# Attention and mixture-of-experts kernel on one core: masks of three score tiles and the second-layer bias of the experts written into PSUM by DVE, two weight roundings moved from ACT to POOL

## The chip, the cores and the metric

The kernel runs on one core of a Trainium2 chip. The metric is the device time of one execution in microseconds (us). Nothing runs on the other cores. The engines of the core are TensorE (PE, with its weight loads PEld), VectorE (DVE), ScalarE (ACT), GpSimd (POOL) and SyncE (SP), which here only issues transfers.

## The reference, cut to what matters

512 tokens of 128 features go through masked attention with 8 heads of 16 features against 512 neighbours, and then through a mixture of 8 experts of which each token uses 2. Both parts are added to their input.

```python
q = (h_target @ Wq.T + bq).reshape(Bt, H, DH)
k = (msg @ Wk.T + bk).reshape(Bt, Bn, H, DH)      # msg = h_neigh + E[edge_types]
scores = einsum('bhd,bnhd->bhn', q, k) / sqrt(DH)
mask = adjacency[:, None, :] == 0
attn = softmax(where(mask, -1e9, scores)); attn = where(mask, 0.0, attn)
x = x + einsum('bhn,bnhd->bhd', attn, v).reshape(Bt, d) @ Wo.T + bo
# experts
top_p, top_idx = top_k(softmax(xt @ Wr + br), 2); weights = top_p / top_p.sum()
xe = xn[None] * ln_g[:, None] + ln_b[:, None]      # xn: layer norm of xt
h = gelu(einsum('end,edh->enh', xe, W1) + b1)      # 8 experts, 128 -> 512
y = einsum('enh,ehd->end', h, W2) + b2             # 512 -> 128
out = x + sum over the two chosen experts of weight * y
```

All eight experts are computed for every token, and a weight of zero drops the six that a token does not use.

## The kernel before

The instruction streams of the five engines are written out by hand in one order each, with semaphores between them. The tokens form two halves of 256 (`TOK`), the heads two groups of four. A unit is one half with one group, so there are four.

**Attention.** For each unit `score(n)` makes 8 score tiles (128 tokens by 512 neighbours) in banks 0 and 1 (`S_BANK`), and DVE reduces each to its masked row maximum (`maximum`, one custom instruction of 128x512). `split_maxima` cuts the negated maxima into two rounded parts (two instructions of 128x8), PE transposes them (`transpose_maxima`), ACT copies them out and SP stores them by a transfer into two extra rows of `QA`. The second pass `transposed_scores(n)`, n = 0 to 31, makes neighbours by tokens: one matmul of the identity with the transposed mask, 512 columns, opens a bank of `X_BANK` (banks 2, 3, 4 in turn), and two matmuls of 256 columns add the scores less the maxima. ACT takes the exponential of 128x512 into `PT`, and after every four of them `weighted_values` runs 16 matmuls. `X_BANK` has three banks, so tile n waits for the exponential of tile n-3. The first pass of a later unit runs between the tiles of the second pass of an earlier one.

**Normalisation and output.** For each unit `transpose_output` on PE and `normalise` on DVE; for each half `transpose_normalised`, `project`, `second_norms`, `transpose_xn2`, `route`, `router`, `router_b`. All of them pass through bank 7 (`MISC`), whose next user on PE waits for its last reader. POOL computes the powers that `second_norms_b` and `router_b` need.

**Experts.** The loop over n = 0 to 63 is two halves of 8 experts (m = n // 4, 0 to 15) with 4 chunks of 128 hidden features. `hidden(n)` is three matmuls of 256 columns (the two rounded parts of the expert's input and of its first-layer weights), ACT takes the gelu into `hid`, and `expert_out(n-4)` runs two matmuls of 128 columns into bank 0 or 1 (by m). They wait for the addition of expert m-2 (`y_used`). `transpose_weights` and `output_bias` make, once for each half, the sum of the second-layer biases by the router's weights: PE transposes the weights to 8 rows, ACT copies them, PE multiplies them with `b2_sb`, and DVE's `start_sum` adds `x2` for the start of the sum `acc`. `add_expert(m)` is two instructions of 128x128, out of PSUM. `expert_in(m+3)` makes the input of a later expert in three instructions of 128x256.

**First-layer weights.** ACT rounds each expert's 128x512 weights (`w1_rounded`), experts 0 to 3 among the exponentials and 4 to 7 among the first gelus, and POOL subtracts (`w1_rest`, one 128x512 instruction for each expert).

## Time and profile before

| what | us |
|---|---|
| median of 3 runs (115.83 to 116.28) | 115.94 |
| the profiled execution, its own time | 116.45 |
| its span, first to last instruction | 114.6 |
| PE busy | 107.6 (94%) |
| DVE busy | 74.9 (65%) |
| ACT busy | 74.1 (65%) |
| POOL busy | 29.1 (25%) |

The profiled execution took 1.85 us more than its span, and 0.51 us more than the median. Times in the rows are counted from the start of the span. The attention fills it to about 55 us and the experts from there to the end. The chain of waits that ended last lies on PE for 83% of the span. A matmul's record is longer than the step to the next one, since matmuls overlap; the step is what it costs the engine.

### The profile page before, as it was taken

The page shows a single profiled execution, that of the slowest core. Times are in us where ns is not written, and L with a number is a line of the kernel's source. Part 1 is how long each engine was busy: PE and PEld are TensorE (multiplying, and loading weights), DVE is VectorE, ACT ScalarE, POOL GpSimd, SP SyncE. Part 2 cuts the span into 40 slices and gives each one's busy share as a digit, 9 for nine tenths or more (in the row PEclk, how much of TensorE's full clock was granted, in tenths as well). Part 3 has the DMA queues.
Part 4 walks back from the last instruction along what each step waited for, and adds up shares of the span by engine and source line. Part 5 has one row for each costly group of instructions (what it writes and reads, how often), then busy time and mean ns, then how long its engine had stood idle before and what let it go on. Part 6 is the DMA issues. An engine that isn't in the chain of part 4 may idle for free.

```text
span 114.6 us, 2414 instructions
## 1 busy us (share of the span) xinstructions
PE 107.6 (94%) x836; PEld 88.4 (77%) x836; DVE 74.9 (65%) x260; ACT 74.1 (65%) x157; POOL 29.1 (25%) x42
## 2 busy tenths in 40 slices
PE   5867999799999999999999999999999999999991
PEld 2434757467666667767799999999899999999991
DVE  5887799884376793258959577959966455662231
ACT  1437999575799588586897576556446565655630
POOL 5438970373041240040235047202000000000000
PEclk9999999976999999999999999999999999999999
DMA  2888893500500230600000000000000100000001
GB/s 45 230 285 215 176 373 137 170 21 23 163 3 0 84 108 0 181 5 6 0 0 0 0 6 3 0 0 0 6 0 3 46 6 0 0 0 0 0 6 46
DMA packets 8953, 6.71 MB, mean 59 GB/s; under 512 B 1046, under 2 KB 7374, under 8 KB 8942
## 3 DMA queue, kind: packets, MB, share of 16 engines
q1 hardware_dynamic: 7838, 5.96, 16.6%
q0 software_dynamic: 160, 0.14, 1.7%
q10 hardware_dynamic: 944, 0.46, 1.4%
q8 instruction: 7, 0.11, 0.4%
q14 instruction: 4, 0.03, 0.1%
HBM read 6.20 MB, written 0.26 MB: 56 GB/s over the span
## 4 chain that ended last, share of the span: by engine, by line
PE 83%; DVE 6%; DMA 3%; ACT 2%; issue 1%; SPq 1%; POOL 1%; DVEq 0%; ACTq 0%
PE bank L582 23%; PE bank L568 8%; PE bank L440 7%; PE bank L570 7%; PE bank L569 7%; PE bank L477 6%; PE bank L480 6%; PE bank L495 6%; DMA cols<-in_L_gnn_E_dram 3%; DVE junk L909 3%; PE bank L419 2%; PE bank L709 2%; PE bank L552 1%; PE bank L380 1%; PE bank L395 1%
## 5 line engine op out<-in xcount | busy, mean ns | idle before, releaser
L817 ACT ACTIVATE PT<-bank,cols 128x256 f32<-128x256 f32 x64 | 30.1, 476 | 19.0 <-PE bank L570 19.0
L582 PE MATMUL bank<-w_sb,PT 128*128 128x128 f32 x240 | 36.5, 275 | 0.0
L582 PEld LDWEIGHTS bank<-w_sb,PT 128*128 128x128 f32 x240 | 31.8, 191 | 0.0
L909 DVE CUSTOM_DVE_ANT_0 junk<-bank,maskb 128x512 bf16<-128x512 f32 x32 | 21.7, 690 | 7.0 <-PE bank L440 6.9
L568 PE MATMUL bank<-xe_part,w_part 128*128 128x256 f32 x64 | 23.3, 364 | 0.0
L768 ACT ACTIVATE PT<-bank 128x512 f32<-128x512 f32 x32 | 18.1, 595 | 4.5 <-PE bank L480 4.0
L1028 DVE SCALAR_TENSOR_TENSOR acc<-bank,wexp,acc 128x128 f32<-128x128 f32 x32 | 9.8, 345 | 14.8 <-PE bank L582 14.0
L480 PE MATMUL bank<-QA,KA 66*128 66x256 f32 x64 | 19.0, 390 | 0.0
L570 PE MATMUL bank<-xe_part,w_part 128*128 128x256 f32 x64 | 18.0, 282 | 0.0
L569 PE MATMUL bank<-xe_part,w_part 128*128 128x256 f32 x64 | 18.0, 282 | 0.0
L322 POOL TENSOR_TENSOR w_part<-w_sb,w_part 128x512 fp32r<-128x512 f32 x8 | 10.3, 1293 | 21.8 <-ACT w_part L776 21.8
L440 PE MATMUL bank<-KA,QA 66*128 66x512 f32 x32 | 14.1, 448 | 1.7 <-DVE mx L909 0.9
L480 PEld LDWEIGHTS bank<-QA,KA 66*128 66x128 f32 x64 | 13.1, 204 | 1.1
L568 PEld LDWEIGHTS bank<-xe_part,w_part 128*128 128x128 f32 x64 | 12.2, 191 | 0.9 <-issue 0.4
L477 PE MATMUL bank<-maskT,identb 128*128 128x512 bf16 x32 | 12.9, 403 | 0.0
L569 PEld LDWEIGHTS bank<-xe_part,w_part 128*128 128x128 f32 x64 | 12.3, 192 | 0.0
L570 PEld LDWEIGHTS bank<-xe_part,w_part 128*128 128x128 f32 x64 | 12.1, 189 | 0.0
L440 PEld LDWEIGHTS bank<-KA,QA 66*128 66x128 f32 x32 | 6.3, 197 | 4.0 <-DVE mx L909 1.3
L1013 DVE TENSOR_TENSOR xe_part<-xe,xe_part 128x256 fp32r<-128x256 f32 x16 | 8.9, 553 | 0.5
L495 PE MATMUL bank<-PT,Va 128*32 128x256 f32 x128 | 8.6, 385 | 0.0
L738 ACT ACTIVATE QA<-bank 64x256 fp32r<-64x256 f32 x16 | 6.0, 375 | 3.5 <-PE bank L419 3.3
L477 PEld LDWEIGHTS bank<-maskT,identb 128*128 128x128 bf16 x32 | 3.3, 104 | 5.3 <-issue 3.5
(139 smaller groups left out, 135.4 us busy)
## 6 DMA issues: line engine op xcount, KB each, us to landing
w_sb<-in_L_ffn_W_dram SPq DMA_DIRECT2D x16, 256.0 KB, 5.1
adj_sb<-in_adj_dram SPq DMA_DIRECT2D x2, 512.0 KB, 5.6
hn_sb<-in_L_gnn_h_neigh_dram ACTq DMA_DIRECT2D x1, 256.0 KB, 3.9
x_sb<-in_x_dram SPq DMA_DIRECT2D x1, 128.0 KB, 3.1
x_sb<-in_x_dram ACTq DMA_DIRECT2D x1, 128.0 KB, 4.0
out_dram<-acc SPq DMA_DIRECT2D x1, 128.0 KB, 1.8
out_dram<-acc SPq DMA_DIRECT2D x2, 64.0 KB, 1.5
bv_bc<-in_L_gnn_bv_dram POOLq DMA_DIRECT2D x1, 64.0 KB, 4.1
```

Source lines behind the costliest of these rows:

```text
L322: pool.tensor_tensor(w1_part[:, e, 1, :], w1_sb[:, e, :], w1_part[:, e, 0, :].bitcast(F32), ALU.subtract).then_inc(w1part_ready, 1)
L440: pe.matmul(bank[S_BANK[n % 2]][:], QA[:, G * g + j, t * P:(t + 1) * P], KA[:, G * g + j, :], start=True, stop=True).then_inc(s_done, 1)
L477: pe.matmul(b[:], identb[:], maskT[:, 2 * ip:2 * ip + 2, half * TOK:(half + 1) * TOK], start=True, stop=False)
L480: last = pe.matmul(b[:, k * TOK:(k + 1) * TOK], KA[:, head, i * P:(i + 1) * P], QA[:, head, half * TOK:(half + 1) * TOK], start=False, sto ...
L495: last = pe.matmul(bank[O_BANK[u % 2]][HEAD_ROWS * j:HEAD_ROWS * (j + 1), 0:TOK], Va[:, i, G * g + j, :], PT[:, (G * q + j) % NP_RING, k * ...
L568: pe.matmul(b[:, 0:TOK], w[:, 0, :], xe_part[:, z, 0, :], start=True, stop=False)
L569: pe.matmul(b[:, 0:TOK], w[:, 0, :], xe_part[:, z, 1, :], start=False, stop=False)
L570: pe.matmul(b[:, 0:TOK], w[:, 1, :], xe_part[:, z, 0, :], start=False, stop=True).then_inc(f1_done, 1)
L582: last = pe.matmul(bank[S_BANK[m % 2]][:, t * P:(t + 1) * P], hid[:, n % NH_RING, t * P:(t + 1) * P], w2_sb[:, e, c, :], start=(c == 0 and ...
L768: act.activation(PT[:, n % NP_RING, :], bank[X_BANK[n % len(X_BANK)]][:], ACT.Exp).then_inc(exp_done, 1)
L817: act.activation(hid[:, n % NH_RING, :], bank[X_BANK[(NU * NX_U + n) % len(X_BANK)]][:, 0:TOK], ACT.Gelu, bias=cols[:, C_B1 + n % HALF_E:C ...
L909: dve.tensor_tensor_reduce(out=junk[:, n % 2, :], in0=bank[S_BANK[n % 2]][:], in1=maskb[:, unit[u][0] * HT + t, :], scale=1.0, scalar=-3e3 ...
```

## The change

**Masks of three tiles.** For n = 22, 23 and 24 the identity matmul with the mask is left out. DVE copies the mask (bf16, 128x512) into the bank instead (`seed_masks`), and the two score matmuls add to it. DVE's three copies stand between `normalise(1)` and `second_norms(0)`.

**Bias of the second layer.** `transpose_weights`, ACT's copies of their result, `output_bias` and the second `start_sum` are gone. The eight bias rows arrive spread over all 128 partitions (`b2_bc`, which reuses the memory of the first half of the adjacency), by one transfer of SP that stands behind the maxima of the second unit. The first expert's bias is added by the new `start_sum()`, two instructions of 128x128. For each later expert `seed_bias(m)` writes the bias into the PSUM bank before the matmuls of `expert_out`, one copy of 128x256 (two of 128x128 for the last), and it stands right behind `add_expert(m-2)`. The first matmul of an expert now waits for `y_seeded` where it waited for `y_used`. Expert 8 starts from `x2`.

**First-layer weights.** POOL rounds the weights of experts 4 and 5 itself, in the order 0, 4, 1, 5, 2, 3 during the attention. ACT rounds 6 and 7 behind gelus 6 and 10.

**Order.** `transpose_xn2(0)` and `route(0)` stand one tile later, `transpose_output(2)` behind hidden 3 (was 2), `transpose_output(3)` behind hidden 8 (was 5). On DVE `add_expert(0)` and `seed_bias(2)` stand ahead of `normalise(3)`, and `router_b(1)` stands behind `add_expert(4)` and `seed_bias(6)`, no longer ahead of `add_expert(4)`.

```diff
+    W1_BY_POOL = (4, 5)
+    W1_ORDER = (0, 4, 1, 5, 2, 3, 6, 7)
...
+                    if u == 1:
+                        sp.wait_ge(maskb_ready, HT)
+                        sp.dma_start(adj_sb[:, 0:HT, :].bitcast(F32).rearrange("p t n -> p (t n)"),
+                                     b2.rearrange("e d -> (e d)").partition_broadcast(P)).then_inc(in_b2, 16)
...
             def w1_rest(e):
-                pool.wait_ge(w1hi_ready, e + 1)
+                if e in W1_BY_POOL:
+                    pool.wait_ge(in_w1[e], 16)
+                    step(pool.tensor_scalar(w1_part[:, e, 0, :], w1_sb[:, e, :], 1.0, None, ALU.mult))
+                else:
+                    pool.wait_ge(w1hi_ready, W1_BY_ACT.index(e) + 1)
...
+                if n in SEEDED:
+                    pe.wait_ge(seeded, SEEDED.index(n) + 1)
+                else:
+                    pe.matmul(b[:], identb[:], maskT[:, 2 * ip:2 * ip + 2, half * TOK:(half + 1) * TOK], start=True, stop=False)
...
-                    if m >= 2:
-                        pe.wait_ge(y_used, m - 1)
+                    if m == 0:
+                        pe.wait_ge(nmaxT_ready, len(maxima_of))
+                        pe.wait_ge(s_used, NU * NS_U)
+                    else:
+                        pe.wait_ge(y_seeded, m)
...
-                if n == 26:
+                if n == 27:
                     transpose_xn2(0)
-                if n == 28:
+                if n == 29:
                     route(0)
...
-                if n == 2:
+                if n == 3:
                     transpose_output(2)
-                if n == 5:
+                if n == 8:
                     transpose_output(3)
-                if n == 7:
-                    transpose_weights(0)
-                if n == 9:
-                    output_bias(0)
...
-                if n == 27:
-                    transpose_weights(1)
-                if n == 29:
-                    output_bias(1)
...
+            def seed_masks(n):
+                u, r = n // NX_U, n % NX_U
+                half, ip = unit[u][0], r // G
+                dve.wait_ge(maskT_ready, half + 1)
+                dve.wait_ge(exp_done, n - len(X_BANK) + 1)
+                dve.tensor_copy(bank[X_BANK[n % len(X_BANK)]][:].rearrange("p (i t) -> p i t", i=2),
+                                maskT[:, 2 * ip:2 * ip + 2, half * TOK:(half + 1) * TOK]).then_inc(seeded, 1)
...
+            def seed_bias(m):
+                e = m % NE
+                if m == 1:
+                    dve.wait_ge(in_b2, 16)
+                if m == LAST:
+                    dve.wait_ge(o_ready, NU)
+                    for k in range(HT):
+                        last = dve.tensor_copy(product(m, k), b2_bc[:, e, :])
+                else:
+                    last = dve.tensor_copy(bank[S_BANK[m % 2]][:, 0:TOK].rearrange("p (t d) -> p t d", t=HT),
+                                           b2_bc[:, e, :].unsqueeze(1).broadcast_to([P, HT, D]))
+                last.then_inc(y_seeded, 1)
```

Three places of the engines' orders, before and after. A row is the line, the operation, what it writes and reads, and the waits; lines of the changed kernel have numbers of their own.

PE around tiles 22 to 24, `project(0)` among them, in the kernel before:

```order
L477 MATMUL bank3<-maskT,identb 128x512 [waits exp_done]
L480 MATMUL bank3<-QA,KA 128x256 x2
L519 MATMUL bank7<-wT,o_natT 128x128 [waits onatT_ready]
...
L477 MATMUL bank4<-maskT,identb 128x512 [waits exp_done]
L480 MATMUL bank4<-QA,KA 128x256 x2
L477 MATMUL bank2<-maskT,identb 128x512 [waits exp_done,nmax_in]
L480 MATMUL bank2<-QA,KA 128x256 x2
```

The same place in the changed kernel, the second matmul of each pair left out:

```order
L497 MATMUL bank3<-QA,KA 128x256 [waits seeded,exp_done]
...
L537 MATMUL bank7<-wT,o_natT 128x128 [waits onatT_ready]
...
L497 MATMUL bank4<-QA,KA 128x256 [waits seeded,exp_done]
...
L497 MATMUL bank2<-QA,KA 128x256 [waits seeded,exp_done,nmax_in]
...
L494 MATMUL bank3<-maskT,identb 128x512 [waits exp_done]
```

The three mask matmuls are gone, and each tile waits for DVE's copy.

DVE behind the router of the second half, from the input of expert 7 to the addition of expert 5, in the kernel before (L1010 to L1013 is `expert_in`, L985 to L993 `router_b`, L1028 `add_expert`):

```order
L1013 TENSOR_TENSOR xe_part<-xe,xe_part 128x256 [waits dve_step]
L985 TENSOR_SCALAR dgap<-egap 128x2 [waits egap_ready]
...
L993 TENSOR_TENSOR wexp<-wfirst,wsecond 128x16 [waits dve_step]
L1028 SCALAR_TENSOR_TENSOR acc<-bank0,wexp,acc 128x128 [waits f2_done]
...
L1010 TENSOR_SCALAR xe<-xn2T,cols 128x256 [waits xn2T_ready,f1_done,cols_ready,y_used]
...
L1028 SCALAR_TENSOR_TENSOR acc<-bank1,wexp,acc 128x128 [waits f2_done]
```

The same place in the changed kernel (L1002 to L1005, L984 to L992, L1043, and L1024 is `seed_bias`):

```order
L1005 TENSOR_TENSOR xe_part<-xe,xe_part 128x256 [waits dve_step]
L1043 SCALAR_TENSOR_TENSOR acc<-bank0,wexp,acc 128x128 [waits f2_done]
...
L1024 COPY bank0<-adj_sb 128x256 [waits y_used]
L984 TENSOR_SCALAR dgap<-egap 128x2 [waits egap_ready]
...
L992 TENSOR_TENSOR wexp<-wfirst,wsecond 128x16 [waits dve_step]
L1002 TENSOR_SCALAR xe<-xn2T,cols 128x256 [waits f1_done,xn2T_ready,cols_ready]
...
L1043 SCALAR_TENSOR_TENSOR acc<-bank1,wexp,acc 128x128 [waits f2_done]
...
L1024 COPY bank1<-adj_sb 128x256 [waits y_used]
```

The addition moved ahead of `router_b`, and a copy of the bias stands behind each addition.

POOL during the attention, in the kernel before (L317 makes `xb`, L322 is the subtraction of `w1_rest`, L331 the powers of the second norms):

```order
L317 TENSOR_TENSOR xb<-x_sb,bo_bc 128x128 [waits in_bias_bc]
L317 TENSOR_TENSOR xb<-x_sb,bo_bc 128x128 x3
L322 TENSOR_TENSOR w_part<-w_sb,w_part 128x512 [waits w1hi_ready] x4
L331 TENSOR_TENSOR rvw<-vw,half_pow 128x2 [waits vw_ready]
L331 TENSOR_TENSOR rvw<-vw,half_pow 128x2
```

The same place in the changed kernel:

```order
L336 TENSOR_TENSOR w_part<-w_sb,w_part 128x512 [waits w1hi_ready]
L333 TENSOR_SCALAR w_part<-w_sb 128x512 [waits in_w1_4]
L336 TENSOR_TENSOR w_part<-w_sb,w_part 128x512 [waits pool_step]
L336 TENSOR_TENSOR w_part<-w_sb,w_part 128x512 [waits w1hi_ready]
L333 TENSOR_SCALAR w_part<-w_sb 128x512 [waits in_w1_5]
L336 TENSOR_TENSOR w_part<-w_sb,w_part 128x512 [waits pool_step]
L336 TENSOR_TENSOR w_part<-w_sb,w_part 128x512 [waits w1hi_ready] x2
```

Two roundings and two subtractions come in between the four subtractions, and they wait for nothing that comes later than the weights.

## Rows read from the trace of the kernel before

**Rows 1.** The page: line engine op, tiles, count | busy us, mean ns | idle before.

```profile
L909 DVE CUSTOM_DVE_ANT_0 junk<-bank,maskb 128x512 bf16<-128x512 f32 x32 | 21.7, 690 | 7.0 <-PE bank L440 6.9
```

**Rows 2.** Busy time in stretches: from:to, length, us busy of each engine, clock, DMA.

```profile
22.00:24.00 2.00, 1.48 (x8) 0.96 (x8) 1.75 (x7) 0.42 (x2) 2.00 (x3) 1.00 0.58 172
24.00:28.00 4.00, 4.00 (x15) 2.93 (x16) 2.50 (x9) 2.81 (x7) 2.18 (x4) 0.57 0.02 6
70.00:80.00 10.00, 10.00 (x90) 10.00 (x88) 8.13 (x39) 5.76 (x13) 2.94 (x4) 1.00 0.00 1
```

**Rows 3.** The chain that ended last, in the attention: start us, us, what.

```profile
35.67 0.23 PE bank L477
35.91 0.24 PE bank L480 x2
```

**Rows 4.** The timeline of DVE, attention: start us, us, engine line, tiles [idle before].

```profile
45.07 0.35 DVE L931 TENSOR_TENSOR o_nat<-bank,rden 128x64 f32<-128x64 f32 x2
47.96 0.42 DVE L938 TENSOR_TENSOR x<-bank,xb 128x256 f32<-128x256 f32 x1 [2.54 <-PE bank L519]
50.30 0.60 DVE L956 TENSOR_SCALAR xn<-x,mv,rvw 128x128 f32<-128x128 f32 x2 [0.84 <-POOL rvw L331]
```

**Rows 5.** The chain that ended last, in the experts: PE's `expert_out` matmuls.

```profile
61.33 0.45 PE bank L582 x4
62.35 0.44 PE bank L582 x4
63.16 0.44 PE bank L582 x4
...
64.80 0.44 PE bank L582 x4
...
78.99 0.44 PE bank L582 x4
...
81.07 0.51 PE bank L582 x4
81.94 0.44 PE bank L582 x4
...
83.56 0.45 PE bank L582 x4
```

**Rows 6.** The timeline of ACT and PE at the first gelus.

```profile
57.13 0.84 ACT L817 ACTIVATE PT<-bank,cols 128x256 f32<-128x256 f32 x2
...
57.39 0.38 PE L504 MATMUL bank<-ident,O_sb 128*128 128x128 f32 x2
...
57.66 0.39 PE L568 MATMUL bank<-xe_part,w_part 128*128 128x256 f32 x1
```

**Rows 7.** The timeline of DVE, router and additions of the second half.

```profile
76.26 0.36 DVE L969 SCALAR_TENSOR_TENSOR logits<-bank,sdb,br_bc 128x8 f32<-128x8 f32 x2 [1.27 <-PE bank L536]
...
80.19 0.60 DVE L1028 SCALAR_TENSOR_TENSOR acc<-bank,wexp,acc 128x128 f32<-128x128 f32 x2
```

**Rows 8.** The timeline of POOL, and of DVE and PE beside it.

```profile
12.53 3.85 POOL L308 TENSOR_SCALAR maskb<-adj_sb 128x512 bf16<-128x512 int32 x2
15.12 0.16 DVE L919 SCALAR_TENSOR_TENSOR nmax_part<-mx,nmax_part 128x4 fp32r<-128x4 f32 x1
23.21 1.70 POOL L317 TENSOR_TENSOR xb<-x_sb,bo_bc 128x128 f32<-128x128 f32 x4
24.52 0.41 DVE L918 TENSOR_SCALAR nmax_part<-mx 128x8 fp32r<-128x8 f32 x1
32.92 1.28 POOL L322 TENSOR_TENSOR w_part<-w_sb,w_part 128x512 fp32r<-128x512 f32 x1 [6.09 <-ACT w_part L776]
34.85 0.17 DVE L919 SCALAR_TENSOR_TENSOR nmax_part<-mx,nmax_part 128x8 fp32r<-128x8 f32 x1
36.21 0.38 PE L450 MATMUL bank<-ident,nmax_part 128*8 128x128 f32 x2
61.69 1.52 DVE L1013 TENSOR_TENSOR xe_part<-xe,xe_part 128x256 fp32r<-128x256 f32 x1
```

More of the change, by code:

```diff
@@ L62, in gnn_ffn_kernel @@
     HALF_E = NE * FC
+    W1_BY_POOL = (4, 5)
+    W1_ORDER = (0, 4, 1, 5, 2, 3, 6, 7)
+    W1_BY_ACT = [e for e in W1_ORDER if e not in W1_BY_POOL]
     LAST = NHALF * NE - 1
@@ L334, in _ @@
                 if half == 0:
-                    for e in range(NE // 2, NE):
+                    for e in W1_ORDER[6:]:
                         w1_rest(e)
@@ L476, in transposed_scores @@
                 b = bank[X_BANK[n % len(X_BANK)]]
-                pe.matmul(b[:], identb[:], maskT[:, 2 * ip:2 * ip + 2, half * TOK:(half + 1) * TOK], start=True, stop=False)
+                if n in SEEDED:
+                    pe.wait_ge(seeded, SEEDED.index(n) + 1)
+                else:
+                    pe.matmul(b[:], identb[:], maskT[:, 2 * ip:2 * ip + 2, half * TOK:(half + 1) * TOK], start=True, stop=False)
                 for k in range(2):
@@ L480, in transposed_scores @@
                     last = pe.matmul(b[:, k * TOK:(k + 1) * TOK], KA[:, head, i * P:(i + 1) * P],
-                                     QA[:, head, half * TOK:(half + 1) * TOK], start=False, stop=(k == 1))
+                                     QA[:, head, half * TOK:(half + 1) * TOK], start=False, stop=(k == 1),
+                                     skip_group_check=n in SEEDED)
                 last.then_inc(st_done, 1)
@@ L539, in route @@
                 misc_uses.append((logits_used, half + 1))
-            def transpose_weights(half):
-                pe.wait_ge(wexp_ready, half + 1)
-                misc_free()
-                for t in range(HT):
-                    last = pe.transpose(bank[MISC][0:NE, t * P:(t + 1) * P], wexp[:, half * HT + t, :], ident[:])
-                last.then_inc(wexpT_done, 1)
-                misc_uses.append((wexpT_ready, half + 1))
-            def output_bias(half):
-                misc_free()
-                for t in range(HT):
-                    last = pe.matmul(bank[MISC][:, t * P:(t + 1) * P], wexpT[:, half, t * P:(t + 1) * P], b2_sb[:],
-                                     start=True, stop=True)
-                last.then_inc(b2_done, 1)
-                misc_uses.append((acc0_ready, half + 1))
             def hidden(n):
@@ L820, in _ @@
                     output(NU - 1)
[L821 to L824 removed]
+                if n % FC == 2 and FC < n < FC * 3:
+                    w1_rounded(W1_BY_ACT[3 + n // FC])
                 if n == 12:
@@ L1013, in expert_in, with start_sum @@
                 dve.tensor_tensor(xe_part[:, z, 1, :], xe[:, z, :], xe_part[:, z, 0, :].bitcast(F32), ALU.subtract).then_inc(xe_ready, 1)
+            def start_sum():
+                dve.wait_ge(in_b2, 16)
+                dve.wait_ge(wexp_ready, 1)
+                for t in range(HT):
+                    last = dve.scalar_tensor_tensor(out=acc[:, 1, t, :], in0=b2_bc[:, 0, :], scalar=wexp[:, t, 0:1],
+                                                    in1=x2[:, t, :], op0=ALU.mult, op1=ALU.add)
+                last.then_inc(acc0_ready, 1)
+            def seed_bias(m):
+                e = m % NE
+                if m == 1:
+                    dve.wait_ge(in_b2, 16)
+                if m == LAST:
[6 more added lines that the diff above has]
+                last.then_inc(y_seeded, 1)
             def product(m, k):
@@ L1021, in add_expert @@
                     dve.wait_ge(wexp_ready, half + 1)
+                    if half == 0:
+                        dve.wait_ge(acc0_ready, 1)
                 if m < LAST:
@@ L1028, in add_expert @@
                     last = dve.scalar_tensor_tensor(out=acc[:, e % 2, t, :], in0=product(m, k),
-                                                    scalar=wexp[:, t, e:e + 1], in1=acc[:, 1 - e % 2, t, :],
+                                                    scalar=wexp[:, t, e:e + 1],
+                                                    in1=x2[:, t, :] if m == NE else acc[:, 1 - e % 2, t, :],
                                                     op0=ALU.mult, op1=ALU.add)
@@ L1055, in _ @@
             normalise(2)
+            start_sum()
+            expert_in(NXE_RING)
+            add_expert(0)
+            seed_bias(2)
             normalise(3)
-            expert_in(NXE_RING)
-            start_sum(0)
-            for m in range(NHALF * NE):
-                if 0 < m < NHALF * NE - NXE_RING:
+            for m in range(1, NHALF * NE):
+                if m < NHALF * NE - NXE_RING:
                     expert_in(m + NXE_RING)
+                add_expert(m)
+                if m + 2 <= LAST:
+                    seed_bias(m + 2)
                 if m == 4:
                     router_b(1)
-                add_expert(m)
                 if m == 1:
```

48 lines of the change are left out of this document (20 added, 28 removed).

## The prediction

> **What bounds the kernel now.** I read the chain that ended last first: it lies on PE for 83% of the span. Next the busy time in stretches: in 70 to 80 us PE is busy for 10.00 of 10.00 us at the full clock, DVE for 8.13, ACT for 5.76 [rows 2]. So every matmul that goes is worth its step, as long as DVE, which takes over the work, keeps up. Then the steps themselves, in the chain. In the experts one round (a hidden chunk and an output chunk) takes 0.81 us, 62.35 to 63.16 [rows 5]; the rounds that hold something else stand out as longer. Last the timelines of DVE, ACT and POOL around each place where the change sets a new wait.
>
> **The masks of tiles 22 to 24.** In the chain one mask matmul of 512 columns takes 0.23 us and the two score matmuls 0.24 together [rows 3]. Three go: 3 x 0.23 = 0.70 us (0.69, rounded up for the steps of 0.24). Is it passed on? Tile n must wait for DVE's copy. The copy is 512 elements per partition at the pace of DVE's 512-element maximum, 0.69 us [rows 1]; the nearest lower row is 256 elements from PSUM in 0.42 us [rows 4], so 0.4 to 0.7 us each, and I take 0.69. DVE ends `normalise(1)` at 45.42 (45.07 + 0.35) and idles 2.54 us until the projection, whose reader starts at 47.96 [rows 4]. Three copies fill 2.07 us of it: they end near 46.15, 46.85 and 47.55. Tile 22 and the projection lie on PE ahead of the projection's reader: with 0.47 for the tile (0.23 + 0.24) and 0.44 for four matmuls of 128 columns [rows 3, 5], the tile starts near 47.0, so its copy is there. Without its mask, tile 23 follows the projection near 47.6, and tile 24 a quarter of a microsecond later, near 47.8. Each copy is in time, the last with 0.2 to 0.3 us to spare. Since only tile 22 stands ahead of the projection, its reader comes 0.23 us earlier, at 47.73, some 0.2 us behind the last copy, and `xn` ends 0.23 us earlier, at 50.67 instead of 50.90 (50.30 + 0.60) [rows 4]. Left at its old place, `transpose_xn2(0)` would hold PE there and give only 0.23 us on. It moves behind tile 27, a step of 0.47 us (0.23 + 0.24), so PE asks for `xn` at about 0.47 - 0.70 = 0.23 us against before, just when it comes. So the whole 0.70 us goes on. The move of `route(0)` follows it and costs nothing: DVE reads the logits only behind two expert inputs.
>
> **The bias of the second layer.** What goes from PE, by the chain's steps less 0.81 for each round [rows 5]: the first transposition of the weights 62.35 - 61.33 - 0.81 = 0.21; the first bias matmuls 64.80 - 63.16 - 0.81 = 0.83; the second transposition 81.07 - 78.99 - 2 x 0.81 = 0.46, of which half was a wait for `wexp` behind `router_b(1)`; the output chunk behind it 81.94 - 81.07 - 0.81 = 0.06, a wait for `add_expert(4)`; the second bias matmuls 83.56 - 81.94 - 0.81 = 0.81. Sum 2.37 us. ACT's two copies and POOL's and ACT's changed share go too, but PE does not wait for them there: no term.
>
> **What DVE adds.** A bias copy of 256 elements per partition is priced by the 256-element addition out of PSUM, 0.42 us [rows 4], with 0.04 between: 0.46 for each expert. Where both rounds and DVE are steady, an expert gives PE 4 x 0.81 = 3.24 us, and DVE about 1.2 for the input, 0.64 for the addition (0.60 + 0.04) [rows 7] and 0.46: 2.3, and the copy has nearly four rounds after the addition. It hides there. The tight place is the second half's router. `router(1)` starts at 76.26 after an idle 1.27 us [rows 7], which absorbs the copies before it. From there to the start of `add_expert(4)` at 80.19 are 3.93 us, with the input of expert 7 and `router_b` in them. Now the addition and its copy (0.64 + 0.46) come before `router_b`; behind it come the next input (1.2), `add_expert(5)` (0.64) and its copy (0.46). The copy for expert 7 ends at 76.26 + 3.93 + 1.10 + 2.30 = 83.6. PE asks for it two experts' worth on: the output chunk at 78.99 plus 6 x 0.80 = 83.8 in the chain, 0.15 earlier by the matmul's first start, so 83.65. That is even: I take a wait of 0.1 us, between 0 and 0.5. The copy for expert 6 ends at 79.8 and is asked for at 80.4.
>
> **A step that loses its cover.** `transpose_output(2)` at 57.39 ran while PE waited for the first gelu (57.13, 0.84 for two) before hidden 3 at 57.66 [rows 6]. Hidden 3 still waits for that gelu; behind it the transposition costs its step, the 0.21 us of the other transpositions, I take 0.22. `transpose_output(3)` was uncovered before and stays so: nothing.
>
> **The transfer of the bias.** It stands on SP behind the second unit's maxima and ahead of two weight transfers, which are needed by the experts some 30 us later; the maxima themselves are issued before it, the next ones about 10 us after. No term. DVE first asks for it near 43.3.
>
> **Sum.** 0.70 + 2.37 - 0.22 - 0.10 = 2.75 us off. The profiled execution of 116.45 becomes 113.70, its span of 114.6 becomes 111.85; the median of 115.94, 0.51 below it, becomes 113.2.
>
> **Rival 1: POOL holds DVE in the attention.** POOL now works from 34.20 (32.92 + 1.28) on, first the rounding and then the subtraction of expert 5, where it idled. The maxima of the third unit are cut by DVE at 34.65 and 34.85, and PE transposes them at 36.21 [rows 8]. For: a DVE instruction can stand still behind POOL. The subtraction of an input took 1.52 us instead of 0.42 behind a POOL subtraction, and the same cut of the maxima 0.41 instead of 0.17 until POOL's last addition of 23.21 to 24.91 ended [rows 8]. Against: beside POOL's only long single-input operation, 12.53 to 16.38, the second cut took its 0.16 us [rows 8]. The rounding is single-input too. Its length lies between half of the two-input 1.28 and the 1.93 of that row (3.85 / 2). If it holds the first cut and the subtraction the second one, the cuts end at 34.20 + (0.65 to 1.93) + 1.28 + 0.2, 36.3 to 37.6, and PE waits 0.1 to 1.4 us: 113.3 to 114.6, at a middle length of 1.28 some 113.9. If only the first cut is held, it ends by 36.2 and costs nothing. The Trainium skill ("SBUF — State Buffer", Who interferes with whom) says that a DVE instruction with two SBUF inputs and a GpSimd one that reads SBUF block each other for the whole instruction. By that rule this rival would be the forecast; the row of 0.16 us is against it, those of 1.52 and 0.41 for it.
>
> **Rival 2: DVE late in the second half's router.** A bias copy at the 0.69 of the large maximum, or one input held once more behind a POOL subtraction as at 61.69, 1.1 us [rows 8]. Four copies lie between the second norms and 83.6, so 4 x 0.27 + 0.1 = 1.2 us: 114.3.
>
> **Rival 3: slower than before.** The wait of rival 1 at its longest, 1.4 us near 36.2, and PE's clock falls behind it. This happened once: in 22 to 24 PE was busy for 1.48 of 2.00 us, and in the 4 us behind it the granted clock was 0.57, a mean between 2.4 and 1.2 GHz [rows 2], a loss of 4 x 0.43 = 1.7 us. Then 115.94 - 2.75 + 1.4 + 1.7 = 116.3. It decides from a wait of 1.05 us on, and only if the clock does fall.
>
> **Rival 4: the masks give nothing.** The exponentials, not PE, set the pace in tiles 22 to 31, and the 0.70 us turns into waits: 113.9. Against: in the chain PE follows on PE in the attention, not on ACT [rows 3].
>
> **How the numbers follow.** Forecast 0.52, rival 1 0.24, rival 2 0.10, rival 4 0.07, rival 3 0.03, and 0.04 for more gain than summed (no wait, no lost cover: 115.94 - 3.07 = 112.9, and small waits that go). The range 112.7 to 114.6 holds all but rival 3 and half of the other tails. A difference of 0.5%, 0.6 us, is about what a measurement of this kernel can tell from no change. Only rival 3 and what I have overlooked end above 115.36: faster 0.92, same 0.04, slower 0.04.
>
> **What would show it.** Masks: the copies 0.4 to 0.7 us each, all before 47.8, and the first hidden chunk 0.70 us earlier than in the trace before. Bias: steps of 0.81 through rounds 7 to 31 but for the transpositions, projection and router; a copy of 0.42 us behind each addition; PE's wait for expert 7's output under 0.2 us. Rival 1: the cuts of the third unit longer than 0.17 us and PE idle ahead of their transposition. Rival 3: a second stretch with a clock under 1. The prediction is wrong if the gain is under 2 us with the cuts untouched, or if the copies take more than 0.7 us.

## The result, and the profile after

| | before | changed |
|---|---|---|
| median of 4 runs on one chip | 115.88 us (115.59 to 116.28) | 112.37 us (112.04 to 112.65) |
| ratio | | 0.9693, 95% interval 0.9654 to 0.9733 |
| profiled execution, its span | 116.45 us, 114.6 us | 112.30 us, 110.5 us |

The page of the changed kernel, busy time by engine:

```profile
PE 103.4 (94%) x821; PEld 85.2 (77%) x821; DVE 79.7 (72%) x279; ACT 72.3 (65%) x153; POOL 31.3 (28%) x43
```

PE was busy for 107.6 us before and DVE for 74.9, so PE lost 4.2 us of busy time and DVE gained 4.8. The change takes 3.5 us off where 2.75 was forecast, and 112.37 lies 0.33 us under the low end of the range (112.7). The sign holds, and so do the main steps of the mechanism. About half of the 0.8 us between the forecast of 113.2 and 112.37 isn't in the change but in the time that I started from.

Busy time in stretches, changed kernel (columns as in [rows 2]):

```profile
22.00:24.00 2.00, 1.56 (x8) 0.95 (x7) 1.84 (x6) 0.26 (x2) 1.75 (x3) 1.00 0.58 173
24.00:28.00 4.00, 3.77 (x30) 2.73 (x33) 3.71 (x11) 3.81 (x10) 3.26 (x5) 1.00 0.03 6
70.00:80.00 10.00, 10.00 (x90) 10.00 (x89) 8.95 (x40) 6.04 (x13) 0.76 (x1) 1.00 0.01 2
```

Against [rows 2], DVE's busy time in 70 to 80 us rose from 8.13 to 8.95 and PE stays without a gap: DVE took the work over. But the second line differs for no reason that the change gives. The granted clock in 24 to 28 us was 0.57 in the profiled execution before and is 1.00 here. So the two profiles can't be subtracted; the first experiment below is about that.

The chain that ended last, changed kernel, around tiles 22 to 26 (start us, us, what). L494 is the mask matmul, L497 the scores, L537 the projection, L513 the weighted sums, L546 `transpose_xn2(0)`:

```profile
45.78 0.44 PE bank L497 x2
46.22 0.44 PE bank L537 x4
46.66 0.47 PE bank L497 x4
47.14 0.23 PE bank L494
...
48.66 0.32 PE bank L494
48.98 0.23 PE bank L497 x2
49.22 0.23 PE bank L494
49.45 0.24 PE bank L497 x2
49.69 0.33 PE bank L546
```

The timeline of DVE over the same time. L918 are the three mask copies:

```profile
43.94 0.35 DVE L930 TENSOR_TENSOR o_nat<-bank,rden 128x64 f32<-128x64 f32 x2
44.21 1.87 DVE L918 CAST bank<-maskT 128x512 f32<-128x512 bf16 x3
46.70 0.42 DVE L937 TENSOR_TENSOR x<-bank,xb 128x256 f32<-128x256 f32 x1 [0.63 <-PE bank L537]
...
49.04 0.60 DVE L955 TENSOR_SCALAR xn<-x,mv,rvw 128x128 f32<-128x128 f32 x2 [0.83 <-POOL rvw L345]
```

The three copies take 1.87 us together, 0.62 for each (their records overlap; one alone is 0.68 to 0.69 long), out of the idle 2.54 us of [rows 4]; 0.63 is left. `xn` ends at 49.64 and PE asks for it at 49.69, directly behind tile 27's scores. No wait was made here.

The second half's router on DVE, with the additions (L1043) and the copies behind them, where [rows 7] stood before:

```profile
73.56 0.36 DVE L968 SCALAR_TENSOR_TENSOR logits<-bank,sdb,br_bc 128x8 f32<-128x8 f32 x2 [0.47 <-PE bank L554]
...
75.90 0.60 DVE L1043 SCALAR_TENSOR_TENSOR acc<-bank,wexp,acc 128x128 f32<-128x128 f32 x2
76.53 0.43 DVE L1024 COPY bank<-adj_sb 128x256 f32<-128x256 f32 x1
...
79.26 0.43 DVE L1005 TENSOR_TENSOR xe_part<-xe,xe_part 128x256 fp32r<-128x256 f32 x1
79.60 0.60 DVE L1043 SCALAR_TENSOR_TENSOR acc<-bank,wexp,acc 128x128 f32<-128x128 f32 x2
80.24 0.43 DVE L1024 COPY bank<-adj_sb 128x256 f32<-128x256 f32 x1
```

The chain there, where [rows 5] stood; L585 is `expert_out`:

```profile
77.91 0.44 PE bank L585 x4
...
78.71 0.44 PE bank L585 x4
...
79.51 0.44 PE bank L585 x4
...
80.31 0.44 PE bank L585 x4
...
81.11 0.44 PE bank L585 x4
```

The rounds shown are 0.80 us each: no bias matmul, no transposition of weights, and the copy that ends at 80.67 is in time.

POOL and DVE at the third unit's maxima (timelines), where [rows 8] stood. L333 is the new rounding, L336 a subtraction, L909 and L910 the two cuts:

```profile
24.82 0.41 DVE L909 TENSOR_SCALAR nmax_part<-mx 128x8 fp32r<-128x8 f32 x1
...
33.03 1.48 POOL L333 TENSOR_SCALAR w_part<-w_sb 128x512 fp32r<-128x512 f32 x1
33.51 0.17 DVE L909 TENSOR_SCALAR nmax_part<-mx 128x8 fp32r<-128x8 f32 x1
33.72 0.17 DVE L910 SCALAR_TENSOR_TENSOR nmax_part<-mx,nmax_part 128x8 fp32r<-128x8 f32 x1
34.60 2.54 POOL L336 TENSOR_TENSOR w_part<-w_sb,w_part 128x512 fp32r<-128x512 f32 x2
```

Both cuts ran their 0.17 us in the middle of POOL's rounding. Rival 1 did not come about.

### The profile page after: what moved, and what is told of

The parts are those of the page before. It is cut to its first block, busy times and chain, and to the rows that moved or that the text cites. A ratio compares the mean times of both kernels' runs of the same rounds, so it can differ in the third digit from the quotient of the medians.

```text
span 110.5 us, 2391 instructions
## 1 busy us (share of the span) xinstructions
PE 103.4 (94%) x821; PEld 85.2 (77%) x821; DVE 79.7 (72%) x279; ACT 72.3 (65%) x153; POOL 31.3 (28%) x43
## 3 DMA queue, kind: packets, MB, share of 16 engines
HBM read 6.72 MB, written 0.26 MB: 63 GB/s over the span
## 4 chain that ended last, share of the span: by engine, by line
PE 77%; DMA 8%; ACT 6%; SPq 4%; DVE 2%; issue 1%
PE bank L585 24%; PE bank L497 7%; PE bank L570 7%; PE bank L494 7%; PE bank L571 7%; PE bank L572 7%; PE bank L513 6%; DMA KA<-minus_ones 5%; PE bank L454 5%; DMA QA<-nmaxT 2%; PE bank L704 2%; ACT KA L733 2%; PE bank L433 1%; ACT QA L733 1%; DVE junk L900 1%; ACT L812 1%
## 5 line engine op out<-in xcount | busy, mean ns | idle before, releaser
L585 PE MATMUL bank<-w_sb,PT 128*128 128x128 f32 x240 | 36.4, 274 | 0.0
L585 PEld LDWEIGHTS bank<-w_sb,PT 128*128 128x128 f32 x240 | 31.8, 190 | 0.0
L570 PE MATMUL bank<-xe_part,w_part 128*128 128x256 f32 x64 | 23.2, 363 | 0.1
L497 PE MATMUL bank<-QA,KA 66*128 66x256 f32 x64 | 17.7, 371 | 0.0
L1043 DVE SCALAR_TENSOR_TENSOR acc<-bank,wexp,acc 128x128 f32<-128x128 f32 x30 | 9.2, 346 | 10.4 <-PE bank L585 9.5
L454 PE MATMUL bank<-KA,QA 66*128 66x512 f32 x32 | 13.5, 432 | 1.7 <-DVE mx L900 0.9
L336 POOL TENSOR_TENSOR w_part<-w_sb,w_part 128x512 fp32r<-128x512 f32 x8 | 10.2, 1284 | 12.6 <-ACT w_part L771 12.4
L497 PEld LDWEIGHTS bank<-QA,KA 66*128 66x128 f32 x64 | 12.2, 195 | 1.2 <-issue 0.4
L570 PEld LDWEIGHTS bank<-xe_part,w_part 128*128 128x128 f32 x64 | 12.3, 192 | 0.8 <-issue 0.4
L494 PE MATMUL bank<-maskT,identb 128*128 128x512 bf16 x29 | 11.3, 388 | 0.2 <-DMA QA<-nmaxT 0.2
L513 PE MATMUL bank<-PT,Va 128*32 128x256 f32 x128 | 8.6, 385 | 0.0
L1005 DVE TENSOR_TENSOR xe_part<-xe,xe_part 128x256 fp32r<-128x256 f32 x16 | 6.8, 426 | 0.5
L1002 DVE TENSOR_SCALAR xe<-xn2T,cols 128x256 f32<-128x256 f32 x16 | 6.5, 408 | 0.8 <-ACT xn2T L775 0.8
```

What stands on the lines that cost most here:

```text
L336: pool.tensor_tensor(w1_part[:, e, 1, :], w1_sb[:, e, :], w1_part[:, e, 0, :].bitcast(F32), ALU.subtract).then_inc(w1part_ready, 1)
L454: pe.matmul(bank[S_BANK[n % 2]][:], QA[:, G * g + j, t * P:(t + 1) * P], KA[:, G * g + j, :], start=True, stop=True).then_inc(s_done, 1)
L494: pe.matmul(b[:], identb[:], maskT[:, 2 * ip:2 * ip + 2, half * TOK:(half + 1) * TOK], start=True, stop=False)
L497: last = pe.matmul(b[:, k * TOK:(k + 1) * TOK], KA[:, head, i * P:(i + 1) * P], QA[:, head, half * TOK:(half + 1) * TOK], start=False, sto ...
L513: last = pe.matmul(bank[O_BANK[u % 2]][HEAD_ROWS * j:HEAD_ROWS * (j + 1), 0:TOK], Va[:, i, G * g + j, :], PT[:, (G * q + j) % NP_RING, k * ...
L570: pe.matmul(b[:, 0:TOK], w[:, 0, :], xe_part[:, z, 0, :], start=True, stop=False)
```

## The experiments

Twelve kernels, four to a chip, each beside the kernel before. "At full clock" means executions whose mean granted clock was 0.998 or more; those at low clock had 0.985 or less.

**1. Where the two kernels part.** Two runs settle it: the changed kernel again (its profile had the low clock in 24 to 28 us, as the one before had) and the kernel before again (its profile was at full clock, as the changed one's).

> The changed kernel once more, in more rounds, for the size of the gain and for the granted clock of each execution, of both kernels. Theory (clock): the edits take 2.9 us of work from the chain, and the rest of the measured 3.5 us is a stretch of low clock near 24 to 28 us that the kernel before has and the changed one has not. Then executions of the kernel before differ in clock as they differ in time (0.985 in those near 116), the changed ones stand at 1.0, and the gain is 3.3 to 3.7 us. Rival (edits): the edits are worth 3.5 us by themselves, and the clock is the same in both on average.

> The kernel before, unchanged, for a profile to set beside that of the changed kernel. Theory 1: the change is worth 2.9 us (masks 0.59, bias 2.42, less 0.13 of cover), and the rest of the measured 3.5 us is that the three executions shown at first were slower than the kernel usually is: its median here is 115.3 to 115.9, and an execution with TensorE at full granted clock throughout has a span near 113.6. Theory 2: the change is worth the whole 3.5 us and one step of it is still unseen: at full clock the starts of TensorE's matmuls lie 3.5 us apart at the end of the two kernels, with a step outside attention, the second router and the experts.

Measured: changed 112.45 us, ratio 0.973 (0.9702 to 0.9757); before once more 115.94 us over 10 runs, ratio to itself 1.0018 (0.9975 to 1.0062). The theory on record for the first of the two missed: the gain was 3.1 us and not 3.3 to 3.7, and the changed kernel has the stretch at low clock too, in one of its seven executions here.

Busy time in stretches, kernel before, second profile (in the second profile of the changed kernel the row of 24 to 28 us shows 0.57):

```profile
22.00:24.00 2.00, 1.35 (x7) 0.70 (x6) 2.00 (x8) 0.87 (x2) 0.99 (x1) 1.00 0.80 238
24.00:28.00 4.00, 3.76 (x23) 2.61 (x21) 3.56 (x11) 3.24 (x8) 3.25 (x6) 1.00 0.02 4
```

PE's timeline of the second profile of the kernel before (L358 transpositions of the neighbours' features, L495 weighted sums, L568 the first matmul of a hidden chunk):

```profile
4.70 1.09 PE L358 MATMUL bank<-ident,hn_sb 128*128 128x128 f32 x4
...
45.48 1.07 PE L495 MATMUL bank<-PT,Va 128*32 128x256 f32 x16
...
57.29 0.39 PE L568 MATMUL bank<-xe_part,w_part 128*128 128x256 f32 x1
57.75 0.35 PE L568 MATMUL bank<-xe_part,w_part 128*128 128x256 f32 x1
...
83.36 0.36 PE L568 MATMUL bank<-xe_part,w_part 128*128 128x256 f32 x1
```

And of the first profile of the changed kernel (L372, L513 and L570 are the same matmuls, L522 is `transpose_output(2)`):

```profile
4.72 0.63 PE L372 MATMUL bank<-ident,hn_sb 128*128 128x128 f32 x4 [0.34 <-DMA hn_sb<-in_L_gnn_h_neigh_dram]
...
44.71 1.07 PE L513 MATMUL bank<-PT,Va 128*32 128x256 f32 x16
...
55.93 0.38 PE L570 MATMUL bank<-xe_part,w_part 128*128 128x256 f32 x1
...
56.39 0.38 PE L522 MATMUL bank<-ident,O_sb 128*128 128x128 f32 x2
...
56.53 0.36 PE L570 MATMUL bank<-xe_part,w_part 128*128 128x256 f32 x1
...
79.71 0.36 PE L570 MATMUL bank<-xe_part,w_part 128*128 128x256 f32 x1
```

Subtracting start from start gives how far ahead the changed kernel is at each place. The same was done for the two profiles at low clock, the first of the kernel before and the second of the changed one. In these the weighted sums start at 45.85 and 45.80, hidden 3 at 57.66 [rows 6] and 57.02, and chunk 31 at 83.77 and 80.86. The line of the kernel before, then the two of the changed one:

```profile
83.77 0.36 PE L568 MATMUL bank<-xe_part,w_part 128*128 128x256 f32 x1
```

```profile
57.02 0.39 PE L570 MATMUL bank<-xe_part,w_part 128*128 128x256 f32 x1
...
80.86 0.36 PE L570 MATMUL bank<-xe_part,w_part 128*128 128x256 f32 x1
```

| place | both at full clock | both at low clock | the step |
|---|---|---|---|
| weighted sums ahead of the masks | 0.77 | 0.05 | ahead of the change, see below |
| hidden 3 | 1.36 | 0.64 | masks 0.59 |
| hidden 4 | 1.22 | 0.51 | lost cover -0.14, -0.13 |
| hidden chunk 31 (83.36 before) | 3.65 | 2.91 | bias 2.43, 2.40 |
| last hidden chunk | 3.86 | 2.91 | second half's rounds 0.21, 0.00 |

So the steps that the edits touch are worth 0.59 - 0.14 + 2.43 = 2.88 us at full clock and 2.86 at low clock. Within the bias part the steps before and after subtract to 0.23 and 0.81 at the first transposition and bias, 0.48, 0.07 and 0.81 at the second (the remaining 0.03 are small shifts).

The first row of the table isn't the change's. The first transpositions start at the same time (4.70 and 4.72 us), so the inputs weren't late. But they step 0.21 us each in the second profile of the kernel before and 0.11 in the first of the changed one, with a granted clock of 1.00 in both. At the next projection (6.72 and 6.29 us) that has made 0.43 of the 0.77; the rest comes in bit by bit up to 19.6 us. Either pace turns up in either kernel: the first profile of the kernel before has 0.12, the third of the changed one 0.22.

The last row is a term that the prediction doesn't have. From hidden 31 to 63 the kernel before takes 25.81 us in its second profile, where every other round is 0.812 and not 0.80 us long, and 25.81 again in its profile of experiment 6, on another chip. It takes 25.60 in its first profile, and so do all eleven profiles of the changed kernel and of the variants made from it. Such executions of the kernel before thus carry 0.2 us more, in rounds that the change leaves as they are on PE. What makes them longer no run shows.

Theory 1 on the kernel before came out in its terms, not in all of its numbers: the median here was 115.94 (at full clock 115.72), and the full-clock profile had a span of 114.4 us where 113.6 was expected. Over all executions of the kernel before on three chips (55; the four of the first result, whose clocks weren't recorded, are not among them) the median is 115.58; over all of the changed kernel (17, the first four among them) it is 112.53. At full clock it is 115.51 (43) against 112.45 (14). That is 3.07 us, with median spans of 113.6 and 110.7; the steps above come to 2.88, and to 3.09 in executions that have the longer rounds. The executions at low clock are near 116.7 (12 of the 55, the longest 121.47) and 113.9 (3 of the 17), some 1.2 to 1.5 us longer in both kernels.

The median of 115.94 from which the prediction set out stood 0.36 us above the 115.58. The low clock doesn't explain that: the twelve executions at low clock took 116.36 us or more, and the three behind that median took 115.83, 115.94 and 116.28. Six of the 43 at full clock took 115.83 or more as well. By their times the three belong to these, and what lengthened them is open.

**2. The masks alone.** Without the three copies, the mask matmuls back on PE:

```diff
-        SEEDED = (22, 23, 24)
+        SEEDED = ()
...
-            seed_masks(22)
-            seed_masks(23)
-            seed_masks(24)
```

> The changed kernel with the masks of tiles 22 to 24 by matmuls again. Theory: 0.6 us slower than the changed kernel (its trace shows tiles 22 to 24 shorter by 0.58 us: 0.12 for tile 22, 0.23 for each of the other two), clock 1.0 as in the changed kernel. If the rival is right that the edits carry more than their steps, it is slower by 1 us or more at the same clock.

Measured: 113.03 us, 0.58 above the changed kernel on the same chip, ratio to before 0.9782 (0.9748 to 0.9816). It agrees with the 0.59 of the traces and is 0.12 less than the 0.70 forecast. The chain above shows where it is lost. A mask matmul behind the weighted sums takes 0.32 us (48.66), one behind other scores 0.23. Tile 22's pair of scores, which now stands behind the weighted sums itself, takes 0.44, where a pair behind its mask takes 0.24. I read this as the first score matmul's weight load, which the mask had hidden; no run takes the load apart. Tile 22 therefore saves 0.32 + 0.24 - 0.44 = 0.12 us, tiles 23 and 24 their 0.23 each, in sum 0.58.

**3. The weights rounded by ACT.** POOL's share of the first-layer weights undone:

```diff
-    W1_BY_POOL = (4, 5)
-    W1_ORDER = (0, 4, 1, 5, 2, 3, 6, 7)
+    W1_BY_POOL = ()
+    W1_ORDER = (0, 1, 2, 3, 4, 5, 6, 7)
...
```

ACT rounds experts 4 to 7 behind gelus 2, 6, 10 and 14 again, and POOL subtracts four experts in the attention and four after it, as in the kernel before.

> The changed kernel with all first-layer weights rounded by ACT again, in the order of the kernel before. The prediction gave this part no term. If it is right, the time is that of the changed kernel within 0.3 us, as long as the clock is the same. If POOL's work in the attention has anything to do with the low clock, the stretch of 0.5 to 0.6 near 24 to 28 us comes back and the time grows by 1.4 us. If a subtraction of POOL again holds an input of DVE (1.5 us instead of 0.42), PE still does not wait for it.

Measured: 112.62 us, ratio 0.9732 (0.9702 to 0.9762), against 112.45 and 0.973 for the changed kernel. At full clock it is 112.61 against 112.37, within the spread of either; and from 7.4 us to the end PE's matmuls start within 0.04 us of those in the changed kernel's third profile. Who rounds these weights makes no difference for PE.

**4. The bias alone** (the edits of 2 and 3 together):

> The bias part of the change alone, with the order that goes with it: masks by matmuls, all roundings by ACT, as in the kernel before. Theory (steps add up): of the 3.0 to 3.1 us the masks carry 0.6 and the weights nothing, so this is 2.4 to 2.6 us faster than the kernel before at the same clock, near 113.0. Rival: POOL's roundings are worth 0.2 us or more, since ACT was late somewhere; then it lies at 113.2 or above.

Measured: 113.25 us, ratio 0.9768 (0.9717 to 0.9819). At full clock it is 113.22 against 115.55 for the kernel before on that chip: 2.3 us, and the traces give 2.43 - 0.14 = 2.29. The median of 113.25 lies where the rival was put (113.2 or above), but experiment 3 leaves nothing for the roundings to carry. The two parts add up, to the 2.9 us of the steps.

**5. What holds DVE's cut.** Two more subtractions on POOL ahead of the cuts, so that the cuts meet a two-input operation and not the rounding:

```diff
+                for _ in range(2 if e == 1 else 0):
+                    step(pool.tensor_tensor(w1_part[:, e, 1, :], w1_sb[:, e, :], w1_part[:, e, 0, :].bitcast(F32), ALU.subtract))
```

> The changed kernel with expert 1's subtraction on POOL done three times in a row, so that POOL runs two-input subtractions, and not the rounding, when DVE cuts the maxima of the third unit near 33.5 us. Theory (two-input operations of POOL hold DVE, its single-input ones don't): the first cut takes 0.4 to 1.2 us instead of 0.17, the second perhaps as long as a whole subtraction (1.3 us), and PE waits up to 0.8 us for the maxima: 112.4 to 113.2. Rival (nothing on POOL holds these two small instructions): 0.17 us each, as beside the rounding, and the same time.

The timeline of POOL, DVE and PE in this kernel (L337 and L338 subtractions, L911 and L912 the cuts, L466 the transposition of the maxima):

```profile
32.07 2.64 POOL L337 TENSOR_TENSOR w_part<-w_sb,w_part 128x512 fp32r<-128x512 f32 x2 [1.70 <-ACT w_part L773]
33.81 0.94 DVE L911 TENSOR_SCALAR nmax_part<-mx 128x8 fp32r<-128x8 f32 x1
34.78 0.17 DVE L912 SCALAR_TENSOR_TENSOR nmax_part<-mx,nmax_part 128x8 fp32r<-128x8 f32 x1
34.79 1.30 POOL L338 TENSOR_TENSOR w_part<-w_sb,w_part 128x512 fp32r<-128x512 f32 x1
...
35.38 0.38 PE L466 MATMUL bank<-ident,nmax_part 128*8 128x128 f32 x2
```

Here the first cut takes 0.94 us and ends at 34.75, when POOL's subtractions have ended (34.71). The second starts at 34.78, 0.01 us ahead of POOL's next subtraction, and takes its 0.17 beside it; the 1.3 us that the theory allowed it did not come. PE's transposition still starts without a wait: one held cut is covered, as the prediction said, and two would be needed for the loss. The median is 113.63 us, ratio 0.9826 (0.9755 to 0.9897), but of its four executions two were at low clock; the other two had spans of 110.9 on average, near the 110.7 of the changed kernel, and times 2.15 us above their spans.

**6. Filling PE's gaps in 22 to 24 us.** In both kernels, up to two matmuls of 512 columns on idle data ahead of three scores:

```diff
+                for _ in range({13: 1, 14: 2, 16: 1}.get(n, 0)):
+                    misc_free()
+                    pe.matmul(bank[MISC][:], warm[:, 0:P], warm[:], start=True, stop=True)
```

> The kernel before with four dummy matmuls of 512 columns (0.22 us each) where PE waits ahead of score tiles 13, 14 and 16, between 21 and 24 us. They compute nothing that is used. Theory (clock): the clock stays at 1.0 through 24 to 28 us, and the time falls by 0.6 to 1.4 us against the kernel before although PE has more to do. Rival (edits): the clock of that stretch costs nothing that PE's later waits would not have cost anyway, and the time is the same or up to 0.5 us longer.

> The changed kernel with four extra 512-column matmuls on idle data ahead of scores 13, 14 and 16, where TensorE has gaps between 22 and 24 us. In the kernel before, the same filling changed nothing in the median (ratio 0.9995), and none of its 12 executions had a stretch at half the granted clock behind the gaps. Theory 1, the stretch at half clock follows on a thinly used TensorE at 22 to 24 us and costs some 1.0 us when it comes: no execution here is near 113.5, and the median is that of the changed kernel less 0.0 to 0.1 us. Theory 2, it comes by chance, whatever TensorE did before: one execution in five is 1.0 us longer than the others as well.

Busy time in stretches of the kernel before with the filling:

```profile
22.00:24.00 2.00, 1.95 (x9) 0.84 (x9) 2.00 (x8) 0.83 (x2) 1.02 (x1) 1.00 0.77 230
24.00:28.00 4.00, 3.77 (x24) 2.61 (x22) 3.54 (x11) 3.25 (x8) 3.21 (x6) 1.00 0.01 4
```

Measured: 115.45 us before with filling (ratio 0.9995, 0.9967 to 1.0023), 112.50 for the changed kernel with it (0.972, 0.966 to 0.9779) against 112.59 at full clock without. The extra matmuls, four of some 0.22 us, cost nothing measurable: PE waits there for DVE's maxima. The forecast for the kernel before, 0.6 to 1.4 us less, missed; it took the stretch at low clock for a part of every execution. None of the 18 executions with filling was at low clock, against 15 of 72 of the two kernels without it. If the filling changed nothing, 18 without a single one would come in 1.5 cases of 100 (57/72 to the 18th power, with the 15 of 72 taken as the true share), and in 2.5 of 100 if the 15 are dealt out over all 90. That speaks for the theory that the filling keeps the clock up, which is thereby made likely and not more. Four profiles have the stretch. In three (the first of the kernel before, the second of the changed one, the four masks of experiment 7) PE was busy for 1.48, 1.51 and 1.46 of 2.00 us in 22 to 24; in the fourth (the earlier transposition of experiment 7) it was busy for 0.99 of 2.00 in 20 to 22, and the clock was low in 26 to 30. PE's busy time in 22 to 24 us alone doesn't tell what comes: it was 1.35 in the second profile of the kernel before, whose clock held, and 1.48 in the first, whose clock fell.

**7. Three tries at more.** `transpose_output(2)` one iteration earlier, behind hidden 2 instead of behind hidden 3:

```diff
-                if n == 3:
+                if n == 2:
                     transpose_output(2)
```

> The changed kernel with the transposition of the third unit's output behind hidden 2 again, where PE waits for the first gelu. Theory (lost cover): hidden 4 comes 0.13 to 0.15 us earlier in the trace, and the rest with it: 112.3. Rival: nothing moves, since the first output chunks wait for the gelus anyway.

Two more masks by DVE, tiles 20 and 30:

```diff
-        SEEDED = (22, 23, 24)
+        SEEDED = (20, 22, 23, 24, 30)
+            seed_masks(20)
             seed_bias(1)
...
             second_norms_b(0)
+            seed_masks(30)
```

> The changed kernel with two more masks by DVE: tile 20, ahead of the bias copy for expert 1, and tile 30, ahead of the first expert input. Both places are idle on DVE in the changed kernel (1.03 us before 43.50, 0.81 us before 50.75). Theory: a mask behind another tile is worth 0.23 us, one behind the weighted sums 0.12 us, since the first score matmul then shows its weight load. Tiles 20 and 30: the first follows transpositions, the second weighted sums, so 0.35 us in all, 112.1. Rival: DVE comes late with them, and the gain is zero or a loss of up to 0.5 us, seen as a wait of PE ahead of these tiles.

The earlier transposition together with tile 30's mask, and the changed kernel a third time beside it:

> The changed kernel with the transposition of the third attention output moved one iteration forward in the expert loop's beginning, and tile 30's mask copied by VectorE too. By the traces of the two edits alone: the mask saves 0.13 us (its pair of matmuls takes 0.24 less a weight load that then shows), the moved transposition saves 0.0 to 0.1. Theory 1, both stand on the path: 0.1 to 0.2 us below the changed kernel of this batch. Theory 2, the time outside the span or a later wait gives it back: within 0.1 us of it.

> The changed kernel, unchanged, as the measure for the two before it and, with the kernel before on the same chip, for the size of the gain. Theory 1 (the gain is 2.9 us between executions at full granted clock): ratio 0.973 to 0.976. Theory 2 (the gain is 3.5 us): 0.969 to 0.970.

| kernel | median us | ratio to before (95%) | at full clock: us, span |
|---|---|---|---|
| transposition earlier | 112.70 | 0.9705 (0.9653 to 0.9757) | 112.46, 110.7 |
| five masks | 113.34 | 0.9784 (0.9726 to 0.9842) | 113.13, 110.65 |
| both, four masks | 113.13 | 0.9734 (0.9667 to 0.9801) | 112.82, 110.7 |
| changed, third time | 112.93 | 0.9771 (0.9702 to 0.984) | 112.59, 110.75 |

None is better than the changed kernel, and its third ratio, 0.9771, is outside the 0.973 to 0.976 of its theory, with two of six executions at low clock (at full clock 112.59 against 115.42 on that chip is 0.9755). With the earlier transposition the step from hidden 3 to hidden 4 is 0.46 us again and no longer 0.60, in both profiles that have it. So the lost 0.14 comes back on PE, as expected, but the medians don't tell it from nothing. PE's timeline with five masks tells why a mask more brings little (L529 is the transposition of the normalised output):

```profile
43.52 0.48 PE L497 MATMUL bank<-QA,KA 66*128 66x256 f32 x2
43.85 0.39 PE L494 MATMUL bank<-maskT,identb 128*128 128x512 bf16 x1
43.88 0.59 PE L497 MATMUL bank<-QA,KA 66*128 66x256 f32 x2
44.65 0.44 PE L529 MATMUL bank<-ident,o_nat 128*128 128x128 f32 x2 [0.18 <-DVE o_nat L930]
```

Tile 20 alone saves 0.13 us as tile 22 does (its pair steps 0.33 where mask and pair took 0.46 to 0.47), and then PE waits 0.18 for `o_nat`. Between the start and the end of a span the kernels with four or five masks are no longer than the changed one, but their times lie 2.1 and 2.5 us above their spans, the changed kernel's 1.74 to 1.85. The masks aren't needed for that: the kernel of experiment 5, with two more subtractions on POOL, lies 2.15 us above. What lies in that time no profile shows; it stays open.

## Why the prediction was wrong, point by point

- **The base.** This is the step that failed: "the median of 115.94 ... becomes 113.2". I took the median of three executions as the kernel's time and wrote a range around the sum only. Over 55 executions it is 115.58, and from there the forecast 2.75 gives 112.83. At full clock, where all four of the first changed executions were, it is 115.51, 0.43 less than 115.94. Of the 0.8 us between 113.2 and 112.37, these 0.4 are the base's, 0.13 the sum's terms and 0.2 the longer rounds below. The rest, under 0.1, is that the first four changed executions (112.04 to 112.65) were a little under the full-clock median of 112.45. That 115.94 was high is shown; why the three were slow stays open. The low clock of 24 to 28 us, which the prediction used as a price in rival 3, comes in about one of five executions of either kernel. It lengthened the profiled execution, 116.45, but not these three.
- **The rounds of the second half**, no term, 0.2 measured between profiles at full clock. The prediction took 0.81 for every round of the kernel before and let only the rounds with something else in them shrink. In two of its three profiles the kernel before lost 0.21 us over hidden 31 to 63, and in none of the changed kernel's. How many of its executions do isn't known.
- **The masks**, 0.70 forecast, 0.59 measured. That three go and are passed on held, as did the times of the copies (0.62 each, 0.68 to 0.69 for one alone, within 0.4 to 0.7) and the move of `transpose_xn2(0)`. The term was mis-sized at tile 22: "3 x 0.23" took each tile's mask for the same step, where the one behind the weighted sums, removed, gave 0.12.
- **The bias**, 2.37 forecast, 2.43 and 2.40 measured. Each of the five steps read from [rows 5] came off within 0.03. The copy is 0.42 to 0.43 us where the 256-element addition's 0.42 was taken for it.
- **The lost cover**, 0.22 forecast, 0.14 measured. Hidden 3 to hidden 4 was 57.75 - 57.29 = 0.46 us before and is 0.60 now. A hidden chunk alone takes 0.36 (0.80 less the 0.44 of `expert_out`), so 0.10 of idle lay behind hidden 3 as well, and it took a part of the transposition. The prediction called it all uncovered.
- **DVE late for expert 7**, 0.10 forecast, 0 measured. From the router's start to the end of the copy I summed 3.93 + 1.10 + 2.30 = 7.33 us; it was 73.56 to 80.67, 7.11. PE asks for that bank near 80.96 (the output chunk at 81.11 less the 0.15 by which its first matmul starts ahead), so 0.3 us are to spare.
- **Sum**: 2.88 measured, 2.75 forecast. The errors of -0.11, +0.06, +0.08 and +0.10 add up to the 0.13. That it is so near is in part luck: the masks' shortfall hides nearly half of the +0.24 of the other three.
- **Rival 1**, given 0.24, fell. With the rounding's measured 1.48 us its sum would have come to 34.20 + 1.48 + 1.28 + 0.2 = 37.16 against 36.21, a wait of 0.95 us. But the cuts weren't held: both ran 0.17 us within the rounding, while behind POOL's two-input additions and subtractions the same cut takes 0.41 us (24.82) and, in experiment 5, 0.94. The Trainium skill ("SBUF — State Buffer", Who interferes with whom) says that a DVE instruction with two SBUF inputs contends with any GpSimd one that reads SBUF, and that a `tensor_scalar` in a two-port mode can too. The traces agree where POOL has two inputs, and differ where it has one: the second cut reads two SBUF tiles and ran through beside a rounding that reads one. The measurement decides: here only POOL's two-input operations held DVE, and of the two cuts only the one that began behind them.
- **Rivals 2 to 4** fell with the traces: the copies took 0.43 us, all inputs of experts their 0.42 to 0.43 for the subtraction (before, two took 1.52 and 1.38), the masks gave 0.59, and the clock never fell behind a new wait, as there was none.

## What to carry to other kernels

The time that a sum is taken from needs a range of its own: here the median of three executions stood 0.4 us above that of 55. Look also for what in a profile may not belong to every execution, such as a stretch at a lower granted clock or the same matmuls at twice the step; a second profile of the same kernel tells. A matmul that stands first behind other work can give less than its step in the chain when it is removed: here the mask behind the weighted sums gave 0.12 us of its 0.32. Price what follows it with and without. Work copied into PSUM by an engine with known idle time ahead of a known reader came out at its forecast to within a tenth of a microsecond, so such a place is worth looking for with the timeline rather than with the share of busy time.

## What the hardware showed that I had not expected

- The same program runs 24 to 28 us at a granted clock of 0.57 in some executions and at 1.00 in others, on the same chip by the executions' mean clocks (0.985 and 1.0). Such executions are some 1.2 to 1.5 us longer and were 15 of 72 of the two kernels.
- PE's transpositions near 5 us step 0.21 us in some profiles and 0.11 in others, with a granted clock of 1.00 in the row of either.
- POOL rounds 512 elements with one input in 1.48 us, longer than the two-input subtraction's 1.28.
- DVE copies 512 bf16 elements into a PSUM bank as fp32 in 0.62 us each in a row of three, 0.68 to 0.70 for one, and 256 fp32 elements in 0.43. PE then accumulates on them with no opening matmul.
- The time of an execution lies 1.74 to 2.5 us above its span, and differs by kernel: it was 2.1 and 2.5 us with one and two mask copies more, and 2.15 with two more subtractions on POOL.
